# Attention on one Trainium2 core: values in native float32 on column halves, and the maximum's products on 64 rows each

## The chip, the cores and the metric

The kernel runs on the 8 cores of one Trainium2 chip, each core with one of 8 images. The metric is the device time of the slowest core in microseconds (us).

## The reference

Four layers on x (8, 128, 64, 64) in float32; the change lies in the first, attention over the N = 4096 pixels of an image with 64 inner channels:

```python
theta = einsum('kc,bcn->bkn', w_theta, xf)
phi = einsum('kc,bcn->bkn', w_phi, xf)
g = einsum('kc,bcn->bkn', w_g, xf)
attn = softmax(einsum('bkn,bkm->bnm', theta, phi), axis=-1)
y = einsum('bnm,bkm->bkn', attn, g)
out = einsum('ck,bkn->bcn', w_last, y).reshape(B, C, H, W) + x
```

Behind it come a spectral layer with a 3x3 convolution, a 3x3 convolution with resampling, and a layer of linear attention. They are not touched.

## The kernel before, in words

Opening rounds (`rounds`, eight of them, one per 512 pixels): TensorE projects x to phi (L344), theta (L337) and g (L350) in native float32. The other engines split each into a part rounded to float32r (high) and a rest (low): ScalarE copies the high parts (PhS, ThH, gA's first 64 columns, PhA), VectorE subtracts for PhS's lower 64 rows (L1108) and gA's second 64 columns (L1112), GpSimd for ThL (L1479). `firstpass` and `firstmax` already compute the row maxima of the first block.

Attention (`one`, called for NB = 8 blocks of BW = 512 queries; each has MC = 32 steps, one per tile of 128 keys; T = 32 j + i counts them). Each engine walks the same steps in an order written out by hand; only semaphores join them:

- TensorE in step T: `scores(T + 2)`, two float32r products into psS, a ring of NS = 3 banks: PhS by ThH on 128 rows (L400: high and low phi by high theta), PhA by ThL on 66 rows (L401: high phi by low theta, and two rows that take off the maximum). In odd steps `maxpass`, two products ThH by PhS on 128 rows (L373) for the row maximum of the block after, into the two banks of psA. Then `values(T - 3)`: gA by PH (L439, 128 columns: g high and low by the high exponentials) and gA by PL (L443, 64 columns), accumulated in psYH.
- ScalarE: two exponentials per step of the same bank, rounded to PH (L893) and full to E32 (L898); rings of 6.
- GpSimd: `low_part`, PL = E32 - PH (L1475).
- VectorE: `summed` adds every E32 tile into psSum for the softmax's denominator (L1172), and `maximum` reduces both banks of psA in even steps (L1135). psA is used once at a time: `maxpass` waits on a_used for the last reduction.

A block's result is saved by ScalarE in YH (L878), multiplied by wlast in `outputs` (L412, L413), scaled, turned in `back` (L421) and added to X within the block behind; `rows` (L394) brings the maxima into ThL's last rows. wlast holds the same weights for rows 0 to 63 and 64 to 127, so the two halves of YH are added there. In the last block there is no maximum; VectorE has the pads of the next layer (`padded1`) and `prepare` in its place. After it the 3x3 convolution starts (L489).

Four other lines serve the prediction as measures: L557, L566 and L551 in `magnitudes` (native float32: 128x128 by 512 columns; a 128x64 product of 512 columns into PSUM partitions 0 to 63; and small 128x64 products of 64 columns into partitions 64 to 127), L608 in `conv2` (float32r, full width), L310 in `keep_warm` (float32r, 128x128 by 512), L774 (native float32 on 64 rows), and L315 and L321 in `closing` (native float32, 512 columns). The order of issue in `magnitudes` is L551 (sixteen matmuls), L557, then L566 of the round before.

Of the kernel before, what the change touches and what calls it, by code (L numbers as in the profile page):

```python
# [7 lines left out]
N = H * W  # L8
CB = 64
BW = 512  # L10
# [5 lines left out]
PV_LAG = 3  # L16
# [8 lines left out]
NS, NE, NPH, NPL = 3, 6, 6, 6  # L25
# [70 lines left out]
def build(nc, T, out):  # L96
# [3 lines left out]
    with ctx:  # L100
# [50 lines left out]
        gA, at = place("gA", at, [128, MC, 2 * CB], f32r)  # L151
        PH, at = place("PH", at, [128, NPH, BW], f32r)
        PL, at = place("PL", at, [128, NPL, BW], f32r)
        E32, at = place("E32", at, [128, NE, BW])
        total, at = place("total", at, [128, BW])
# [6 lines left out]
        pads_at = at  # L162
# [66 lines left out]
        thH_done, phH_done, thL_done, phL_done, phA_done, g_done = [sem(n) for n in ("thH_done", "phH_done", "thL_done", "phL_done", "phA_done", "g_done")]  # L229
        a_ready, a_used, mx_ready, row_ready, row_written = [sem(n) for n in ("a_ready", "a_used", "mx_ready", "row_ready", "row_written")]  # L230
        s_ready, exp_done, ph_done, pl_done, pvH_done, pvL_done, yH_saved, z_ready, zs_done, zt_ready, x1_done = [sem(n) for n in ("s_ready", "exp_done", "ph_done", "pl_done", "pvH_done", "pvL_done", "yH_saved", "z_ready", "zs_done", "zt_ready", "x1_done")]
        sum_step = sem("sum_step")
# [3 lines left out]
        mx_step, rec_ready, gh_done = sem("mx_step"), sem("rec_ready"), sem("gh_done")  # L236
# [67 lines left out]

        @block.tensor
        def _(pe):
# [26 lines left out]
            def rounds():  # L333
# [5 lines left out]
                def phi(k):  # L339
                    pe.wait_ge(x_in[k], 16)  # L340
                    if k >= 2:
                        pe.wait_ge(phA_done, k - 1)
                        pe.wait_ge(phL_done, k - 1)
                    pe.matmul(psPh[k % 2], wph2[:, :], X[:, columns(k)], start=True, stop=True).then_inc(ph_ready, 1)  # L344
# [10 lines left out]
                for k in range(NB):  # L355
                    phi(k)
                    if k >= 1:
                        pe.wait_ge(phL_done, k)
# [7 lines left out]
                    gee(k)  # L366
                pe.wait_ge(phL_done, NB)
# [13 lines left out]
            def maxpass(j, s):  # L381
# [5 lines left out]
                maxproduct(j, s, psA[:, 0:BW])  # L387
                maxproduct(j, s + 1, psA[:, BW:2 * BW]).then_inc(a_ready, 1)
# [14 lines left out]
            def outputs(g, t):  # L403

                if t == 0:
                    pe.wait_ge(yH_saved, g + 1)
                    pe.wait_ge(sum_step, (g + 1) * MC)
# [17 lines left out]
            def values(T):  # L425
# [1176 lines left out]
```

## Time and profile before

| | us |
|---|---|
| median of the 2 runs shown | 758.5 (752.62 and 764.38) |
| the profiled execution | 752.61 |
| its span, slowest core (core 2) | 750.8 |
| spans of the other cores | 748.9 to 750.4 |
| granted TensorE clock, mean of each core | 0.986 to 0.990 |

The profile is of one execution, on the slowest core. Starts are measured; the end of a matmul is modelled and includes its way through the array, so matmuls overlap in it and the distance from start to start is what they cost. A native float32 matmul is recorded as two. In a group "xN" the first time is the start of the first, the second the time that the group covers.

### The profile page before, as it was taken

Reading aid. Unit: us, or ns where it says so; the run is one execution under the profiler, and the core shown is the slowest. Engines: PE = TensorE matmul, PEld = TensorE weight load, DVE = VectorE, ACT = ScalarE, POOL = GpSimd, SP = SyncE. Lnnn points to the kernel's source line nnn. Section 1 sums busy time; section 2 is a strip of 40 time slices with the busy share of each in tenths; the row PEclk is TensorE's granted clock in tenths of the full one; section 3 lists DMA queues with packets and bytes.
Section 4 is the critical chain, followed back from the end, with each engine's and each line's share of the span. In section 5 each row is a group of like instructions: output and inputs, shape, how many; then the busy total and the mean of one; then the engine's idle time right before and its main releaser. Section 6 shows DMA issues by size and latency. Waiting matters only on the chain.

```text
span 750.8 us, 12762 instructions; the slowest of 8 cores (748.9 to 750.8 us)
## 1 busy us (share of the span) xinstructions
PE 704.4 (94%) x4522; PEld 549.4 (73%) x4522; DVE 540.4 (72%) x917; ACT 478.8 (64%) x1011; POOL 399.1 (53%) x370
## 2 busy tenths in 40 slices
PE   6979999999999999999978998899999999999997
PEld 3546667676766667676656887658899899999973
DVE  3979989898998989897993532554532788874563
ACT  3768878787878778788762346674322777752224
POOL 3359999898998989899986300034000333310000
PEclk9999999999999999999988999999999999999999
DMA  7100000000000000000000000000000000000002
GB/s 196 32 0 1 0 1 1 0 2 1 0 1 1 1 1 0 1 2 0 2 0 1 1 1 2 1 1 1 1 1 1 2 3 2 2 2 1 2 1 112
DMA packets 6238, 7.17 MB, mean 10 GB/s; under 512 B 2199, under 2 KB 3872, under 8 KB 6176
## 3 DMA queue, kind: packets, MB, share of 16 engines
q1 hardware_dynamic: 6176, 6.36, 3.0%
q8 instruction: 36, 0.59, 0.3%
q14 instruction: 26, 0.21, 0.1%
HBM read 4.26 MB, written 2.10 MB: 8 GB/s over the span
## 4 chain that ended last, share of the span: by engine, by line
PE 65%; issue 14%; DVE 11%; ACT 7%; POOL 1%; DMA 1%; SPq 0%; DVEq 0%; ACTq 0%; POOLq 0%
PE banks L373 7%; PE banks L400 6%; PE banks L439 5%; PE banks L401 5%; PE banks L443 5%; DVE banks L1172 5%; PE banks L489 5%; PE banks L696 4%; PE banks L727 4%; DVE mx L1135 2%; ACT E L898 2%; PE banks L739 2%; DVE mx L1130 2%; PE banks L687 2%; ACT PH L893 1%
## 5 line engine op out<-in xcount | busy, mean ns | idle before, releaser
L1475 POOL TENSOR_TENSOR PL<-E,PH 128x512 fp32r<-128x512 f32 x256 | 325.1, 1309 | 27.6 <-ACT E L898 21.9
L1172 DVE TENSOR_TENSOR banks<-E,banks 128x512 f32<-128x512 f32 x240 | 165.9, 691 | 27.4 <-ACT E L898 18.8
L893 ACT ACTIVATE PH<-banks 128x512 fp32r<-128x512 f32 x256 | 157.9, 617 | 39.5 <-PE banks L401 38.8
L898 ACT ACTIVATE E<-banks 128x512 f32<-128x512 f32 x256 | 159.1, 622 | 0.0
L1135 DVE TENSOR_REDUCE mx<-banks 128x2 f32<-128x1024 f32 x112 | 136.7, 1220 | 2.9 <-PE banks L373 2.9
L400 PE MATMUL banks<-ThH,PhS 128*128 128x512 f32 x256 | 107.3, 419 | 6.2 <-ACT E L898 5.7
L443 PE MATMUL banks<-PL,gA 128*64 128x512 f32 x256 | 102.8, 402 | 4.1 <-POOL PL L1475 4.1
L373 PE MATMUL banks<-PhS,ThH 128*128 128x512 f32 x256 | 93.0, 439 | 12.0 <-DVE mx L1135 10.7
L401 PE MATMUL banks<-ThL,PhA 66*128 66x512 f32 x256 | 102.0, 399 | 0.0
L439 PE MATMUL banks<-PH,gA 128*128 128x512 f32 x256 | 101.6, 397 | 0.2 <-ACT YH L878 0.2
L1521 POOL CAST XgH<-XhH 66x132 fp32r<-66x132 f32 x64 | 26.4, 414 | 122.8 <-issue 65.9
L373 PEld LDWEIGHTS banks<-PhS,ThH 128*128 128x128 f32 x256 | 43.6, 190 | 49.0 <-DVE mx L1135 31.1
L400 PEld LDWEIGHTS banks<-ThH,PhS 128*128 128x128 f32 x256 | 48.7, 190 | 31.5 <-ACT E L898 12.4
L439 PEld LDWEIGHTS banks<-PH,gA 128*128 128x128 f32 x256 | 48.9, 191 | 12.2 <-ACT YH L878 0.7
L401 PEld LDWEIGHTS banks<-ThL,PhA 66*128 66x128 f32 x256 | 48.8, 191 | 8.5
L443 PEld LDWEIGHTS banks<-PL,gA 128*64 128x64 f32 x256 | 35.1, 137 | 19.5 <-POOL PL L1475 8.7
L1508 POOL TENSOR_TENSOR X_sb<-X_sb,rtv 64x512 f32<-64x512 f32 x8 | 10.5, 1316 | 64.0 <-ACT rtv L974 64.0
L696 PE MATMUL banks<-dnw_sb,Yt 128*69 128x64 f32 x512 | 43.5, 228 | 0.6 <-DVE Yt L1344 0.5
L1036 ACT ACTIVATE S1H<-banks 66x276 fp32r<-66x276 f32 x64 | 25.4, 397 | 21.6 <-PE banks L680 21.6
L696 PEld LDWEIGHTS banks<-dnw_sb,Yt 128*69 128x69 f32 x512 | 37.0, 142 | 2.5 <-DVE Yt L1344 1.0
L1300 DVE TENSOR_TENSOR XhL<-banks,XhH 66x384 fp32r<-66x384 f32 x22 | 12.0, 552 | 36.0 <-ACT XhH L999 36.0
L1344 DVE SCALAR_TENSOR_TENSOR Yt<-banks,Rl 128x276 f32<-128x276 f32 x64 | 28.5, 446 | 11.0 <-ACT Rl L1041 11.0
(245 smaller groups left out, 1396.7 us busy)
## 6 DMA issues: line engine op xcount, KB each, us to landing
X_sb<-x SPq DMA_DIRECT2D x8, 256.0 KB, 7.2
out<-oo SPq DMA_DIRECT2D x8, 256.0 KB, 2.0
w<-w SPq DMA_DIRECT2D x1, 576.0 KB, 9.0
w<-w SPq DMA_DIRECT2D x1, 288.0 KB, 8.3
wkvc_sb<-wkv SPq DMA_DIRECT2D x1, 128.0 KB
dnm_sb<-dnm SPq DMA_DIRECT2D x1, 69.0 KB
wlast_sb<-wlast SPq DMA_DIRECT2D x1, 65.0 KB
wth_sb<-wth SPq DMA_DIRECT2D x1, 64.0 KB, 2.1
```

The costliest lines, as they stand in the source:

```text
L373: return pe.matmul(to, ThH[:, j * BW + t * 128:j * BW + (t + 1) * 128], PhS[:, columns(k)], start=True, stop=True)
L400: pe.matmul(psS[T % NS][:, :], PhS[:, i * 128:(i + 1) * 128], ThH[:, blk], start=True, stop=False)
L401: pe.matmul(psS[T % NS][:, :], PhA[:, i * 128:(i + 1) * 128], ThL[:, blk], start=False, stop=True).then_inc(s_ready, 1)
L439: pe.matmul(psYH[:, :], gA[:, T % MC, :], PH[:, T % NPH, :], start=T % MC == 0, stop=T % MC == MC - 1).then_inc(pvH_done, 1)
L443: pe.matmul(psYH[0:CB, :], gA[:, T % MC, 0:CB], PL[:, T % NPL, :], start=False, stop=False).then_inc(pvL_done, 1)
L489: last = pe.matmul(to[:, y, x], w1s[:, t, :], part[:, shifted(y, 8 * r + DIL * ky), shifted(x, DIL * kx)], start=n == 0, stop=n == 2 * TAP ...
L696: last = pe.matmul(bank[6 + s][0:HK, (c * 2 + h) * W:(c * 2 + h + 1) * W], Yt[:, s, c * HU + h * HK:c * HU + (h + 1) * HK], dnw[:, :], sta ...
L893: act.activation(PH[:, T % NPH, :], psS[T % NS], ACT.Exp).then_inc(ph_done, 1)
L898: act.activation(E32[:, T % NE, :], psS[T % NS], ACT.Exp).then_inc(exp_done, 1)
L1135: v.reduce_max(mx8[:, j % 2, t:t + 2, k], psA[:, :].rearrange("p (t m) -> p t m", t=2), AX.X).then_inc(a_used, 1)
L1172: v.tensor_tensor(psSum[:, :], E32[:, T % NE, :], psSum[:, :], ALU.add).then_inc(sum_step, 1)
L1475: pool.tensor_tensor(PL[:, T % NPL, :], E32[:, T % NE, :], PH[:, T % NPH, :].bitcast(f32), ALU.subtract).then_inc(pl_done, 1)
```

## The change

- Values: one product per key tile in native float32, g32 (64 columns, not split) by E32. Two key tiles go together (`values(T - 2)` in even steps): the even one into partitions 0 to 63 of psYH, the odd one into 64 to 127. PH, PL, gA, `high`, `low` and `low_part` go, and with them one of the two exponentials.
- The denominator: VectorE adds the odd tiles (`summed`, psSum), GpSimd the even ones (`summed`, evens, in SBUF), and VectorE adds both once per block (`both`).
- The maximum: only the high parts, on 64 rows. The first product of a pair reads rows 0 to 63 (ThH by PhS), the second rows 64 to 127 (ThH's copy by PhD, a copy of phi's high part there).
- Rounds: ScalarE copies PhS (64 rows) and PhD (64 rows); PhA is copied from PhS by GpSimd; VectorE's difference for gA goes. E32's ring grows from 6 to 8.

```diff
@@ -22,7 +21,7 @@
-NS, NE, NPH, NPL = 3, 6, 6, 6
+NS, NE = 3, 8
 TAPS = 9
@@ -148,10 +147,10 @@
         PhA, at = place("PhA", at, [CB + 2, N], f32r)
-        gA, at = place("gA", at, [128, MC, 2 * CB], f32r)
-        PH, at = place("PH", at, [128, NPH, BW], f32r)
-        PL, at = place("PL", at, [128, NPL, BW], f32r)
+        PhD, at = place("PhD", at, [128, N], f32r)
+        g32, at = place("g32", at, [128, MC, CB])
         E32, at = place("E32", at, [128, NE, BW])
+        evens, at = place("evens", at, [128, BW])
         total, at = place("total", at, [128, BW])
@@ -302,6 +302,13 @@
+        def odd_steps(T):
+            return (T + 1) // 2
+
+        def even_steps(T):
+            j, i = divmod(T, MC)
+            return j * (MC // 2 - 1) + max(1, i // 2)
+
         @block.tensor
@@ -339,7 +346,7 @@
                     if k >= 2:
-                        pe.wait_ge(phA_done, k - 1)
+                        pe.wait_ge(phS_done, k - 1)
                         pe.wait_ge(phL_done, k - 1)
@@ -384,8 +393,10 @@
                     pe.wait_ge(a_used, ((j - 1) * MC + s) // 2)
-                maxproduct(j, s, psA[:, 0:BW])
-                maxproduct(j, s + 1, psA[:, BW:2 * BW]).then_inc(a_ready, 1)
+                k, t = divmod(s, 4)
+                at = j * BW + t * 128
+                pe.matmul(psA[:, 0:BW], ThH[0:CB, at:at + 128], PhS[0:CB, columns(k)], start=True, stop=True)
+                pe.matmul(psA[:, BW:2 * BW], ThH[CB:128, at + 128:at + 256], PhD[CB:128, columns(k)], start=True, stop=True).then_inc(a_ready, 1)
@@ -404,7 +415,7 @@
                     pe.wait_ge(yH_saved, g + 1)
-                    pe.wait_ge(sum_step, (g + 1) * MC)
+                    pe.wait_ge(total_done, g + 1)
                     pe.wait_ge(x1_done, g)
@@ -427,20 +438,10 @@
                     pe.wait_ge(yH_saved, j)
-                if i < MC - 1:
-                    high(T)
-                    low(T)
-                else:
-                    low(T)
-                    high(T)
-
-            def high(T):
-                pe.wait_ge(ph_done, T + 1)
-                pe.matmul(psYH[:, :], gA[:, T % MC, :], PH[:, T % NPH, :], start=T % MC == 0, stop=T % MC == MC - 1).then_inc(pvH_done, 1)
-
-            def low(T):
-                pe.wait_ge(pl_done, T + 1)
-                pe.matmul(psYH[0:CB, :], gA[:, T % MC, 0:CB], PL[:, T % NPL, :], start=False, stop=False).then_inc(pvL_done, 1)
+                pe.wait_ge(exp_done, T + 2)
+                for h in range(2):
+                    last = pe.matmul(psYH[h * CB:(h + 1) * CB, :], g32[:, i + h, :], E32[:, (T + h) % NE, :], start=i == 0, stop=i == MC - 2)
+                last.then_inc(pv_done, 1)
@@ -457,15 +458,14 @@
                         maxpass(*ahead(T + LEAD - 1))
-                    if T >= PV_LAG:
-                        values(T - PV_LAG)
+                    if T % 2 == 0 and T >= 2:
+                        values(T - 2)
                     if i in Z_STEPS and not is_first(j):
...
                 if is_last(j):
-                    for T in range(NB * MC - PV_LAG, NB * MC):
-                        values(T)
+                    values(NB * MC - 2)
@@ -845,12 +845,12 @@
                     act.wait_ge(ph_ready, k + 1)
-                    act.activation(PhS[:, columns(k)], psPh[k % 2], ACT.Copy).then_inc(phH_done, 1)
+                    act.activation(PhS[0:CB, columns(k)], psPh[k % 2][0:CB, :], ACT.Copy).then_inc(phS_done, 1)
+                    act.activation(PhD[CB:128, columns(k)], psPh[k % 2][CB:128, :], ACT.Copy).then_inc(phH_done, 1)
...
                     act.wait_ge(g_ready, k + 1)
-                    act.activation(gA[:, 4 * k:4 * k + 4, 0:CB], psG[:, 0:4 * CB].rearrange("p (s k) -> p s k", s=4), ACT.Copy).then_inc(gh_done, 1)
-                    act.activation(PhA[0:CB, columns(k)], psPh[k % 2][0:CB, :], ACT.Copy).then_inc(phA_done, 1)
+                    act.activation(g32[:, 4 * k:4 * k + 4, :], psG[:, 0:4 * CB].rearrange("p (s k) -> p s k", s=4), ACT.Copy).then_inc(g_done, 1)
@@ -887,14 +887,14 @@
                 act.wait_ge(s_ready, T + 1)
-                if T >= NPH:
-                    act.wait_ge(pvH_done, T - NPH + 1)
-                    act.wait_ge(pl_done, T - NPH + 1)
-                act.activation(PH[:, T % NPH, :], psS[T % NS], ACT.Exp).then_inc(ph_done, 1)
                 if T == NE - 2:
...
                 if T >= NE:
-                    act.wait_ge(sum_step, T - NE + 1)
+                    act.wait_ge(pv_done, (T - NE) // 2 + 1)
+                    if T % 2 == 1:
+                        act.wait_ge(odd_step, odd_steps(T - NE))
+                    else:
+                        act.wait_ge(even_step, even_steps(T - NE))
                 act.activation(E32[:, T % NE, :], psS[T % NS], ACT.Exp).then_inc(exp_done, 1)
@@ -1105,12 +1105,7 @@
                     v.wait_ge(phH_done, k + 1)
-                    v.tensor_tensor(PhS[CB:128, columns(k)], psPh[k % 2][CB:128, :], PhS[CB:128, columns(k)].bitcast(f32), ALU.subtract).then_inc(phL_done, 1)
-
-                def gee(k):
-                    v.wait_ge(gh_done, k + 1)
-                    v.tensor_tensor(gA[:, 4 * k:4 * k + 4, CB:2 * CB], psG[:, 0:4 * CB].rearrange("p (s k) -> p s k", s=4),
-                                    gA[:, 4 * k:4 * k + 4, 0:CB].bitcast(f32), ALU.subtract).then_inc(g_done, 1)
+                    v.tensor_tensor(PhS[CB:128, columns(k)], psPh[k % 2][CB:128, :], PhD[CB:128, columns(k)].bitcast(f32), ALU.subtract).then_inc(phL_done, 1)
@@ -1165,19 +1159,24 @@
                 v.wait_ge(exp_done, T + 1)
-                v.wait_ge(sum_step, T)
-                if i == 0:
-                    v.tensor_copy(psSum[:, :], E32[:, T % NE, :]).then_inc(sum_step, 1)
-                elif i < MC - 1:
-                    v.tensor_tensor(psSum[:, :], E32[:, T % NE, :], psSum[:, :], ALU.add).then_inc(sum_step, 1)
+                if i == 1:
+                    v.wait_ge(total_done, j)
+                    v.tensor_copy(psSum[:, :], E32[:, T % NE, :]).then_inc(odd_step, 1)
                 else:
-                    v.wait_ge(z_ready, 2 * j)
-                    v.tensor_tensor(total[:, :], E32[:, T % NE, :], psSum[:, :], ALU.add).then_inc(sum_step, 1)
+                    v.wait_ge(odd_step, odd_steps(T) - 1)
+                    v.tensor_tensor(psSum[:, :], E32[:, T % NE, :], psSum[:, :], ALU.add).then_inc(odd_step, 1)
+
+            def both(j):
+                v.wait_ge(odd_step, odd_steps(j * MC + MC - 1))
+                v.wait_ge(even_step, even_steps(j * MC + MC - 2))
+                v.wait_ge(z_ready, 2 * j)
+                v.tensor_tensor(total[:, :], evens[:, :], psSum[:, :], ALU.add).then_inc(total_done, 1)
...
                     T = j * MC + i
-                    summed(T)
+                    if i % 2 == 1:
+                        summed(T)
                     to, s = ahead(T + LEAD - 2)
@@ -1191,6 +1190,7 @@
                         padded1(PAD_STEPS.index(i))
+                both(j)
@@ -1467,12 +1467,20 @@
-            def low_part(T):
-
+            def summed(T):
+
+                j, i = divmod(T, MC)
                 pool.wait_ge(exp_done, T + 1)
-                if T >= NPL:
-                    pool.wait_ge(pvL_done, T - NPL + 1)
-                pool.tensor_tensor(PL[:, T % NPL, :], E32[:, T % NE, :], PH[:, T % NPH, :].bitcast(f32), ALU.subtract).then_inc(pl_done, 1)
+                if i == 2:
+                    pool.wait_ge(total_done, j)
+                    pool.tensor_tensor(evens[:, :], E32[:, (T - 2) % NE, :], E32[:, T % NE, :], ALU.add).then_inc(even_step, 1)
+                else:
+                    pool.wait_ge(even_step, even_steps(T) - 1)
+                    pool.tensor_tensor(evens[:, :], evens[:, :], E32[:, T % NE, :], ALU.add).then_inc(even_step, 1)
+
+            def phi(k):
+                pool.wait_ge(phS_done, k + 1)
+                pool.tensor_copy(PhA[0:CB, columns(k)], PhS[0:CB, columns(k)]).then_inc(phA_done, 1)
@@ -1481,17 +1489,20 @@
             for k in range(NB):
+                phi(k)
                 theta(k)
...
             for j in range(NB):
-                for T in range(j * MC, (j + 1) * MC):
-                    low_part(T)
+                for T in range(j * MC + 2, (j + 1) * MC, 2):
+                    summed(T)
                 if is_first(j):
...
                     zeros((PH1, PL1), DIL, zero1)
+            pool.wait_ge(even_step, even_steps(NB * MC - 2))
+            pool.wait_ge(total_done, NB)
             pool.wait_ge(c1_ready, 1)
```

## Rows read from the trace of the kernel before

**Rows 1.** The page, part 1: busy us (share of the span) xinstructions.
```profile
PE 704.4 (94%) x4522; PEld 549.4 (73%) x4522; DVE 540.4 (72%) x917; ACT 478.8 (64%) x1011; POOL 399.1 (53%) x370
```

**Rows 2.** Windows from one save of YH to the next: busy us (instructions), granted clock.
```profile
core 2: us, PE busy (x) PEld busy (x) DVE busy (x) ACT busy (x) POOL busy (x), PEclk, DMA share, GB/s
...
139.26:182.70 43.44, 41.93 (x189) 30.29 (x188) 39.99 (x55) 35.29 (x70) 40.10 (x32) 1.00 0.00 1
```

**Rows 3.** Groups by line, five blocks: busy us, mean ns | idle before, releaser.
```profile
L1475 POOL TENSOR_TENSOR PL<-E,PH 128x512 fp32r<-128x512 f32 x162 | 203.0, 1291 | 15.4 <-ACT E L898 11.5 <-PE banks L443 3.7
L1172 DVE TENSOR_TENSOR banks<-E,banks 128x512 f32<-128x512 f32 x150 | 103.7, 691 | 16.7 <-ACT E L898 11.9 <-DVE banks L1172 0.5
L1135 DVE TENSOR_REDUCE mx<-banks 128x2 f32<-128x1024 f32 x81 | 98.8, 1220 | 0.0
L898 ACT ACTIVATE E<-banks 128x512 f32<-128x512 f32 x160 | 98.4, 615 | 0.0
```

**Rows 4.** TensorE's timeline without waits: start us, us, engine line operation tiles.
```profile
197.97 0.39 PE L439 MATMUL banks<-PH,gA 128*128 128x512 f32 x1
198.20 0.40 PE L443 MATMUL banks<-PL,gA 128*64 128x512 f32 x1
198.43 0.39 PE L400 MATMUL banks<-ThH,PhS 128*128 128x512 f32 x1
```

**Rows 5.** TensorE's timeline, native float32 at the end.
```profile
738.55 1.02 PE L315 MATMUL banks<-X_sb,wph_sb 128*128 128x512 f32 x2
739.41 0.59 PE L321 MATMUL banks<-uu,o2t_sb 128*128 128x512 f32 x1
```

**Rows 6.** TensorE's timeline, the stage of magnitudes.
```profile
498.71 0.59 PE L557 MATMUL banks<-Fc,att_sb 128*128 128x512 f32 x1
499.24 0.64 PE L566 MATMUL banks<-sqv,pairsum_sb 128*64 128x512 f32 x1
499.24 0.68 PE L551 MATMUL banks<-ihdft_sb,U 128*64 128x64 f32 x8
499.72 0.59 PE L566 MATMUL banks<-sqv,pairsum_sb 128*64 128x512 f32 x1
499.76 0.63 PE L551 MATMUL banks<-ihdft_sb,U 128*64 128x64 f32 x8
500.32 1.13 PE L557 MATMUL banks<-Fc,att_sb 128*128 128x512 f32 x2
```

**Rows 7.** TensorE's timeline, from 64 columns back to full width.
```profile
510.40 0.59 PE L566 MATMUL banks<-sqv,pairsum_sb 128*64 128x512 f32 x1
510.92 0.45 PE L608 MATMUL banks<-PH,w3H_sb 128*128 128x396 f32 x1
```

**Rows 8.** TensorE's timeline, onto 64 rows and back.
```profile
730.03 0.40 PE L310 MATMUL banks<-w3H_sb 128*128 128x512 f32 x1
730.36 0.37 PE L774 MATMUL banks<-wq_sb,KVm_sb 64*128 64x128 f32 x1
...
730.68 0.38 PE L774 MATMUL banks<-wq_sb,KVm_sb 64*128 64x128 f32 x2
731.00 0.50 PE L310 MATMUL banks<-w3H_sb 128*128 128x512 f32 x1
```

**Rows 9.** TensorE's timeline, first scores after a return to full width.
```profile
130.81 0.50 PE L400 MATMUL banks<-ThH,PhS 128*128 128x512 f32 x1
131.15 0.40 PE L401 MATMUL banks<-ThL,PhA 66*128 66x512 f32 x1
```

**Rows 10.** Timeline of the opening rounds, VectorE.
```profile
37.28 0.42 DVE L1112 TENSOR_TENSOR gA<-banks,gA 128x256 fp32r<-128x256 f32 x1
...
41.15 0.42 DVE L1112 TENSOR_TENSOR gA<-banks,gA 128x256 fp32r<-128x256 f32 x1
```

**Rows 11.** TensorE's timeline at the end of attention.
```profile
393.11 0.40 PE L400 MATMUL banks<-ThH,PhS 128*128 128x512 f32 x1
...
400.61 0.63 PE L489 MATMUL banks<-PH,w1s_sb 128*128 128x512 f32 x1
```

More of the change, by code:

```diff
@@ L15 @@
 SAVE_STEP = 2
-PV_LAG = 3
 PREPARE_AT = 16
@@ L160, in build @@
         mxHL, at = place("mxHL", at, [128, 4, 2])
-        pads_at = at
+        pads_at = ARENA // 64 * 64 - 2 * (-(-HP1 * HP1 * 4 // 64) * 64)
+        assert at <= pads_at
         PH1, PL1_at = place("PH1", pads_at, [128, HP1, HP1], f32r)
@@ L228, in build @@
         th_ready, ph_ready, g_ready = sem("th_ready"), sem("ph_ready"), sem("g_ready")
-        thH_done, phH_done, thL_done, phL_done, phA_done, g_done = [sem(n) for n in ("thH_done", "phH_done", "thL_done", "phL_done", "phA_done", "g_done")]
+        thH_done, phS_done, phH_done, thL_done, phL_done, phA_done, g_done = [sem(n) for n in ("thH_done", "phS_done", "phH_done", "thL_done", "phL_done", "phA_done", "g_done")]
         a_ready, a_used, mx_ready, row_ready, row_written = [sem(n) for n in ("a_ready", "a_used", "mx_ready", "row_ready", "row_written")]
-        s_ready, exp_done, ph_done, pl_done, pvH_done, pvL_done, yH_saved, z_ready, zs_done, zt_ready, x1_done = [sem(n) for n in ("s_ready", "exp_done", "ph_done", "pl_done", "pvH_done", "pvL_done", "yH_saved", "z_ready", "zs_done", "zt_ready", "x1_done")]
-        sum_step = sem("sum_step")
+        s_ready, exp_done, pv_done, yH_saved, z_ready, zs_done, zt_ready, x1_done = [sem(n) for n in ("s_ready", "exp_done", "pv_done", "yH_saved", "z_ready", "zs_done", "zt_ready", "x1_done")]
+        odd_step, even_step, total_done = sem("odd_step"), sem("even_step"), sem("total_done")
         minus_set = sem("minus_set")
@@ L235, in build @@
         xr_padded, xg_padded = sem("xr_padded"), sem("xg_padded")
-        mx_step, rec_ready, gh_done = sem("mx_step"), sem("rec_ready"), sem("gh_done")
+        mx_step, rec_ready = sem("mx_step"), sem("rec_ready")
         names = """setup zero1 p1H_done p1L_done c1_ready c1_moved c1_summed f_done tr_ready tr_act tr_dve
@@ L357, in rounds @@
                     if k >= 1:
+                        pe.wait_ge(phS_done, k)
                         pe.wait_ge(phL_done, k)
@@ L366, in rounds @@
                     gee(k)
+                pe.wait_ge(phS_done, NB)
                 pe.wait_ge(phL_done, NB)
@@ L874, in save_high @@
             def save_high(g, j):
-                act.wait_ge(pvH_done, (g + 1) * MC)
+                act.wait_ge(pv_done, (g + 1) * MC // 2)
                 if not is_first(j):
@@ L1122, in rounds @@
                         firstmax(4 * k - 1)
-                    gee(k)
                 for s in range(MC - 4, MC):
```

## The prediction

> **What bounds the kernel now.** I read the page first, to see whether one engine is full over the whole span: TensorE is busy in 94% of it, but a busy matmul in this trace includes its pipelined tail, so that share alone proves nothing [rows 1]. Next came the table of windows, cut at the saves of YH, which come once in a block of attention. A block takes 43.45 us, and VectorE, GpSimd and TensorE are each busy for 40 to 42 us of it, ScalarE for 35 [rows 2]. Then the groups of instructions over five blocks say what fills them [rows 3]. Of one block (32 key tiles, 16 pairs) VectorE has 32 sums of 0.69 us and 16 maxima of 1.22 us, 41.6 us; GpSimd has 32 low parts of 1.29 us, 41.3 us. Last, TensorE's timeline, for starts and not for durations: where nothing is waited for, one 512-column product follows another at 0.23 to 0.24 us, though each is drawn 0.39 long [rows 4]. A pair of key tiles has ten such products, about 2.37 us, and a block's outputs, turns and rows add some 3.2 us, 0.2 per pair: 16 x 2.57 = 41.1 us. So three engines stand within 5% of each other at 43.45 us, and a change must lighten all three. I work in one unit from here, the pair of key tiles, 43.45 / 16 = 2.72 us now.
>
> **Engines that get lighter.** GpSimd does 15 sums a block in place of 32 low parts; at 1.29 us each, by the operation now there, 19.4 us. (A sum has the same three tiles; half or double that price, 10 to 39 us, still hides.) VectorE does 16 of the 32 sums, one final addition and the 16 maxima: 17 x 0.69 + 16 x 1.22 + some 1.6 of small ones = 33 us. ScalarE loses one of two exponentials: 32 x 0.62 + about 3 = 23 us. None sets a block above 33 us. The waits that are added (both counts of the sums, pv_done, total_done) are met well inside a block longer than that: the ring of E32 is 8 deep, GpSimd needs 1.29 us per 2.7, and behind `both` on VectorE, which waits for GpSimd's last sum, stand the next block's first sum and maximum, on an engine that has over 10 us of a block to spare. I cost them at nothing, at most 0.1 us per pair if the cover is thin.
>
> **TensorE, by starts.** Native float32 over 512 columns is recorded as two matmuls, the second 0.43 us after the first (a group of two is drawn 1.02 long, a single one 0.59), so the product is 0.86 us [rows 5]. Two of those on different column halves: the trace has this form. In the stage of magnitudes a 128x64 product of 512 columns (L566) fills columns 0 to 63 while sixteen small ones (L551) go to columns 64 to 127. The small ones start at 499.24 together with the first matmul of L566, before its second at 499.72, and the full-width L557 starts at 500.32: 1.08 us for both. One after the other they would take some 1.8, as eight small ones alone take 0.52 (499.24 to 499.76) and L566 0.86 [rows 6]. So the two halves do run side by side and independently, and a pair's values cost one time 0.86 us, against four products of 0.23 now. That part alone is even.
>
> The price is at the borders. From the last full-width matmul at 498.71 to L566 at 499.24 are 0.53 us where 0.43 are the rule, and L566's own second comes after 0.48: 0.10 us more to get in, and 0.05 for weights of 64 columns that nothing hides [rows 6]. Out of it, L608 starts 0.52 after L566's second, again 0.10 over [rows 7]. Onto 64 rows: from L310 at 730.03 to L774 at 730.36 are 0.33 us, 0.10 over 0.23; back, from the fourth L774 (0.11 after the third; so 730.80) to L310 at 731.00 are 0.20, 0.09 over [rows 8]. After a return, the first full-width product holds the next one off by 0.34 us (130.81 to 131.15) in place of 0.23: 0.11 us of a 128-column weight load in the open [rows 9]. In the present loop there is no border: L443 writes 64 columns too, as float32r, and the next starts at the usual 0.23 [rows 4].
>
> The Trainium skill says the same thing in "TensorEngine Tiling (Array Packing)", Key Properties: changing the tiling mode, not merely the tile, drains the engine, while tiles of one mode work independently. It speaks against this change, and the trace agrees, with 0.09 to 0.10 us a drain.
>
> The new loop crosses four borders per pair, because scores of full width stand between values and maximum each time. From start to start: last score to values 0.32 (0.21 of columns and the border's 0.10); first to second half of the passes 0.48; values to score 0.53; score to score 0.34; score to maximum 0.33; maximum, both halves beside each other, to score 0.11 + 0.21 + 0.10 = 0.42; score to score 0.34. That is 2.76 us, and 0.2 of outputs, turns and rows as now: 2.96 us per pair, 47.3 us a block, with TensorE alone the bound. The maximum on 64 rows side by side is in no row here; below, the cost is bounded by no border at all and by full serial work, and I take beside each other with borders, by the nearest rows, L774's border and L566's concurrency.
>
> **The sum.** Blocks 0 to 6: 7 x (47.3 - 43.45) = +27 us, and +1.4 us if a tenth of the 2 us a block that TensorE now loses to its near equals stays. The last block has no maximum, so two borders go: 0.32 + 0.48 + 0.53 + 0.34 + 2 x 0.23 = 2.13, plus 0.15 of outputs and turns, 2.28 us per pair, 36.5 us; VectorE's pads and preparations, which fill that block now, may hold it to some 38, an estimate: -5.5 us. After the last score (393.11) TensorE waits for GpSimd's low parts until the convolution starts at 400.61 [rows 11]; now an exponential (0.62), the semaphores and one pair of values (1.4) stand there, about 3.2 us: -4.3 us. In the opening rounds VectorE drops gA's difference, 0.42 us of a round of 3.87, and ScalarE keeps its five copies (PhD's comes for PhA's, which goes to GpSimd and is wanted only by the first scores) [rows 10]; the first rounds wait for DMA, and I take 5 rounds x 0.4: -2 us (0 to -3). Everything behind attention is the same code. The profiled execution took 752.6 us (750.8 of span and 1.8 around it): 752.6 + 27 + 1.4 - 5.5 - 4.3 - 2 = 769.2, and I say 770 us. The median shown, 758.5, is of two runs 12 us apart; my sum stands on the lower one.
>
> **The rivals.** (a) *Borders cost nothing here.* Then TensorE has 0.92 + 0.86 + 0.23 + 0.2 = 2.21 us per pair, 35.4 a block, VectorE 33; at 36.5 a block and 36 in the last, -49 - 7 - 4.3 - 2 = -62: 690 us. For it: three engines are relieved at once. Against: every border in the trace costs the same. If the border's 0.10 stays and only the weights are hidden, 0.37 us less per pair, 2.59, gives 41.4 a block and 726 us. (b) *The 64-row products run at full width*, one after the other and without borders, as the 64-column float32r ones do now: so the 0.33 + 0.42 + 0.34 around the maximum become four starts of 0.23: 2.80 per pair, 44.8 a block, +9.5 + 1.4 - 11.8: 752 us. For it: L443; against: the second one's rows are 64 to 127, and L774 shows a border. (c) *Row halves with borders, but not beside each other*: 0.23 more per pair, 51 us a block: 795 us. (d) *Values not beside each other*: one more pass, 0.43 per pair, makes 128 x 0.43 = 55 us more, 824 us; two passes more, 879 us. Against it are rows 6.
>
> By a sentence of the Trainium skill, "TensorE: Matmul & The Clock Gate", Part 3, matmuls start and end strictly in program order, which is the first case of (d), as the second half would have to wait for the first half's second pass. The trace disagrees: L551's first eight start ahead of L566's second, which stands before them in the program.
>
> **Chances.** My forecast 0.53; (a) with both forms 0.17; (b) 0.13; (c) 0.12; (d) 0.05. What this kernel's measurement can tell from no change is about 2%, 15 us. Of my forecast's share, which spreads some 8 us either way, I put 0.28 above 768 and 0.25 below. Slower: 0.28 + 0.12 + 0.05 = 0.45; within 2%: 0.25 + 0.13 = 0.38; faster: 0.17. The range runs from 745 to 798, which leaves out (a) and (d), 0.22; the likeliest case alone is 761 to 779.
>
> **What would show it.** In the profile after: a block (save of YH to save of YH) of 47 us; VectorE busy for 33 of it and GpSimd for 20; values' four records starting in two pairs at the same time, 0.48 apart; 0.5 us from the second ones to the next score, and 0.34 between the two scores behind; the two maxima starting within 0.02 us of each other, 0.33 behind a score. The forecast is wrong if a block is under 43 us, if the first score behind a border holds the next off by 0.23 and not 0.34, or if TensorE idles for VectorE or GpSimd.

## The result, and the profile after

The changed kernel takes 771.45 us (median of 11 executions; the profiled one 765.72) against 752.81 (median of 10): the ratio is 1.0234, 95% interval 1.0198 to 1.0271. It is slower; whether by 2%, the interval leaves open. Executions in which a die ran at a lower clock are left out of all ratios; for that reason e4 below is told by the spans of four cores, and e6 by the two executions without it.

The profile shows three engines relieved and the kernel no faster for it. First the page, part 1 (busy us, share of the span, instructions) and the granted clock of part 2, in tenths, 9 for 90% or more:

```profile
PE 737.5 (97%) x4522; PEld 455.7 (60%) x4522; DVE 460.3 (60%) x789; ACT 368.1 (48%) x755; POOL 232.4 (30%) x242
...
PEclk9989999999999999999999999999999999999999
```

TensorE's share has gone from 94% [rows 1] to 97%, GpSimd's from 53% to 30%. Next the windows between two saves of YH, which answer to [rows 2], and the last block:

```profile
core 7: us, PE busy (x) PEld busy (x) DVE busy (x) ACT busy (x) POOL busy (x), PEclk, DMA share, GB/s
145.03:192.47 47.44, 47.44 (x189) 18.41 (x190) 31.30 (x40) 21.34 (x39) 19.14 (x16) 1.00 0.00 1
...
380.57:415.30 34.73, 34.73 (x143) 15.16 (x144) 26.20 (x51) 17.65 (x34) 19.16 (x15) 1.00 0.00 1
```

A block takes 47.44 us in place of 43.44. VectorE is busy for 31.3 of it (40.0 before), ScalarE for 21.3 (35.3), GpSimd for 19.1 (40.1); TensorE is never without an instruction. The groups over five blocks, beside [rows 3], confirm that no single operation of the others has become dearer:

```profile
L1129 DVE TENSOR_REDUCE mx<-banks 128x2 f32<-128x1024 f32 x80 | 98.1, 1226 | 76.4 <-PE banks L399 76.4
L898 ACT ACTIVATE E<-banks 128x512 f32<-128x512 f32 x160 | 95.6, 598 | 118.6 <-PE banks L412 113.6 <-DVE banks L1167 4.3
L1479 POOL TENSOR_TENSOR evens<-evens,E 128x512 f32<-128x512 f32 x70 | 89.3, 1276 | 120.1 <-ACT E L898 120.1
...
L1167 DVE TENSOR_TENSOR banks<-E,banks 128x512 f32<-128x512 f32 x75 | 51.5, 686 | 0.0
```

GpSimd's sum takes 1.28 us, as its low part did, and the idle times behind the bars are 76, 119 and 120 us, at whose end stands TensorE, directly or behind ScalarE. What TensorE does shows only in its starts. One pair of key tiles, TensorE's timeline (start, length, line):

```profile
206.10 1.08 PE L443 MATMUL banks<-E,g 128*64 128x512 f32 x4
207.11 0.50 PE L411 MATMUL banks<-ThH,PhS 128*128 128x512 f32 x1
207.45 0.40 PE L412 MATMUL banks<-ThL,PhA 66*128 66x512 f32 x1
207.78 0.49 PE L398 MATMUL banks<-PhS,ThH 64*128 64x512 f32 x1
207.78 0.50 PE L399 MATMUL banks<-PhD,ThH 64*128 64x512 f32 x1
208.21 0.50 PE L411 MATMUL banks<-ThH,PhS 128*128 128x512 f32 x1
208.55 0.39 PE L412 MATMUL banks<-ThL,PhA 66*128 66x512 f32 x1
208.87 0.65 PE L443 MATMUL banks<-E,g 128*64 128x512 f32 x2
```

The starts have to be subtracted. From values to values there are 2.77 us: 1.01 for the four records of the values and their exit (drawn as one group of four over 1.08, where four float32 passes in a row would take 1.7), 0.34 to the second score, 0.33 to the maximum, whose two halves start in the same hundredth, 0.43 to the next score, 0.34, and 0.32 back to the values. There are four score products of 0.23 among them; each border around them costs what the rows of the other stages had shown [rows 6 to 9].

### The profile page after: what moved, and what is told of

Its sections match the earlier page's. It is cut to its first block, busy times and chain, and to the rows that moved or that the text cites. A ratio compares the mean times of both kernels' runs of the same rounds, so it can differ in the third digit from the quotient of the medians.

```text
span 763.9 us, 12005 instructions; the slowest of 8 cores (761.2 to 763.9 us)
## 1 busy us (share of the span) xinstructions
PE 737.5 (97%) x4522; PEld 455.7 (60%) x4522; DVE 460.3 (60%) x789; ACT 368.1 (48%) x755; POOL 232.4 (30%) x242
## 4 chain that ended last, share of the span: by engine, by line
PE 82%; issue 10%; ACT 3%; DVE 3%; DMA 1%; POOL 0%; SPq 0%
PE banks L443 17%; PE banks L411 13%; PE banks L412 8%; PE banks L398 6%; PE banks L489 4%; PE banks L696 4%; PE banks L727 4%; PE banks L423 2%; PE banks L739 2%; PE banks L687 1%; DVE mx L1124 1%; PE banks L511 1%; PE banks L678 1%; PE banks L351 1%; PE banks L679 1%
## 5 line engine op out<-in xcount | busy, mean ns | idle before, releaser
L1479 POOL TENSOR_TENSOR evens<-evens,E 128x512 f32<-128x512 f32 x112 | 143.3, 1279 | 180.8 <-ACT E L898 180.8
L443 PE MATMUL banks<-E,g 128*64 128x512 f32 x512 | 138.8, 621 | 0.0
L1167 DVE TENSOR_TENSOR banks<-E,banks 128x512 f32<-128x512 f32 x120 | 82.4, 687 | 10.3 <-ACT E L898 10.2
L398 PE MATMUL banks<-PhS,ThH 64*128 64x512 f32 x112 | 55.7, 498 | 1.3 <-DVE mx L1129 1.3
L399 PE MATMUL banks<-PhD,ThH 64*128 64x512 f32 x112 | 56.1, 501 | 0.0
L443 PEld LDWEIGHTS banks<-E,g 128*64 128x64 f32 x512 | 25.5, 135 | 47.4 <-ACT E L898 31.5
L412 PEld LDWEIGHTS banks<-ThL,PhA 66*128 66x128 f32 x256 | 49.3, 192 | 0.9
L398 PEld LDWEIGHTS banks<-PhS,ThH 64*128 64x128 f32 x112 | 20.6, 184 | 42.6 <-issue 40.6
L608 PE MATMUL banks<-PH,w3H_sb 128*128 128x384 f32 (+3 forms) x99 | 36.0, 364 | 0.0
L608 PE MATMUL banks<-PH,w3L_sb 128*128 128x384 f32 (+3 forms) x99 | 33.9, 342 | 0.0
L608 PE MATMUL banks<-PL,w3H_sb 128*128 128x384 f32 (+3 forms) x99 | 33.9, 342 | 0.0
```

Of the source, the lines that this page charges most:

```text
L398: pe.matmul(psA[:, 0:BW], ThH[0:CB, at:at + 128], PhS[0:CB, columns(k)], start=True, stop=True)
L399: pe.matmul(psA[:, BW:2 * BW], ThH[CB:128, at + 128:at + 256], PhD[CB:128, columns(k)], start=True, stop=True).then_inc(a_ready, 1)
L412: pe.matmul(psS[T % NS][:, :], PhA[:, i * 128:(i + 1) * 128], ThL[:, blk], start=False, stop=True).then_inc(s_ready, 1)
L443: last = pe.matmul(psYH[h * CB:(h + 1) * CB, :], g32[:, i + h, :], E32[:, (T + h) % NE, :], start=i == 0, stop=i == MC - 2)
L608: last = pe.matmul(to[:, y, x], wt[:, 3 * ky + kx, :], part[:, shifted(y, CROWS * r + ky), shifted(x, kx)], start=n == 0, stop=n == 3 * TA ...
L1167: v.tensor_tensor(psSum[:, :], E32[:, T % NE, :], psSum[:, :], ALU.add).then_inc(odd_step, 1)
```

## The experiments

All ratios are against the kernel before on the same chip. "Block" is the time from one save of YH to the next in the middle of attention, the same on all eight cores to 0.1 us where the granted clock is 1.00.

| run | edit, on the changed kernel unless said | block us | kernel us | ratio, interval |
|---|---|---|---|---|
| before | | 43.44 | 752.8 | 1 |
| after | | 47.44 | 771.45 | 1.0234, 1.0198 to 1.0271 |
| e1 | values alone, maximum at full width | 45.19 | 750.6 | 0.996, 0.9943 to 0.9977 |
| e5 | maximum alone, on the kernel before | 44.81 | 764.8 | 1.0163, 1.0141 to 1.0185 |
| e2 | maximum directly behind the values | 44.87 | 748.5 | 0.9933, 0.9908 to 0.9958 |
| e6 | e2, outputs ahead of the values | 44.07 | 740.8 and 743.9 | none |
| e3 | values on one column half | 59.33 | 863.9, one execution | none |
| e4 | maximum on one row half | 51.12 | four cores' spans 787.0 to 789.7 | none |
| f | five idle products more ahead of block 0 | 47.44 | 764.5 | 1.0161, 1.014 to 1.0181 |
| g4 | e1, values by four tiles | 46.40 | 756.4 to 758.6 | 1.0067, 1.0049 to 1.0085 |
| g4b | g4, maxima spaced | 43.2 | 735.95 | 0.9774, 0.9759 to 0.979 |

**e1: the values' change alone.**

```diff
-                pe.matmul(psA[:, 0:BW], ThH[0:CB, at:at + 128], PhS[0:CB, columns(k)], start=True, stop=True)
-                pe.matmul(psA[:, BW:2 * BW], ThH[CB:128, at + 128:at + 256], PhD[CB:128, columns(k)], start=True, stop=True).then_inc(a_ready, 1)
+                maxproduct(j, s, psA[:, 0:BW])
+                maxproduct(j, s + 1, psA[:, BW:2 * BW]).then_inc(a_ready, 1)
```

> The changed kernel with the maximum's two products back at full width on 128 rows (high and low phi), one after the other; the values' change stays. Theory (borders between the array's modes are what costs): the 0.33 + 0.42 + 0.33 us around the maximum become four starts of 0.23, so a pair of key tiles falls from 2.96 to 2.81 us, a block from 47.4 to 44.9 us, the kernel by 7 x 2.5 = 17 us to about 753, ratio to the kernel before 1.00. Rival (the 64-row products do save their half, and the loss lies in the values alone): each pair gets 0.24 us longer, a block 51 us, the kernel 798 us. Rival (another engine than TensorE sets the block): no change, 47.4 us a block.

Measured: the block 45.19 us, the time 750.6. The maximum costs a pass more of the array and the block gets 2.25 us shorter. The rival that the row halves save what they promise is out by 6 us a block; so is the rival of another engine, as the others are as idle as before:

```profile
93.20:138.39 45.19, 45.19 (x189) 22.68 (x188) 31.30 (x40) 21.34 (x39) 19.21 (x16) 1.00 0.00 1
```

**e2: the same matmuls, one border fewer.** The call of `maxpass` moves ahead of `scores` in its step:

```diff
+                    if T % 2 == 1 and not is_last(j) and ahead(T + LEAD - 1)[0] < NB:
+                        maxpass(*ahead(T + LEAD - 1))
                     if i + NS - 1 < MC or not is_last(j):
...
                         scores(T + NS - 1)
-                    if T % 2 == 1 and not is_last(j) and ahead(T + LEAD - 1)[0] < NB:
-                        maxpass(*ahead(T + LEAD - 1))
```

> The changed kernel with the maximum issued ahead of the scores of its step, so that it stands directly behind the values: the same matmuls, three borders a pair in place of four. Theory (borders): values to maximum 0.52, maximum to score 0.42, then 0.34, 0.23, 0.23 between scores, 0.33 + 0.48 for the values: 2.55 in place of 2.76 us, a block 44.1 us in place of 47.4, the kernel 23 us faster than the changed one, about 747, ratio 0.99. Rival (the time is in the matmuls themselves, not between them): no change, 47.4 us a block. Rival (the reduction of the maximum on VectorE is waited for once the order is tighter): a block between the two, with waits of the maximum's products for VectorE in the table of waits.

Measured: 44.87 us a block, ratio 0.9933. Nothing was taken out of the array's work; 2.57 us a block came from the order alone. TensorE's timeline:

```profile
201.93 1.08 PE L443 MATMUL banks<-E,g 128*64 128x512 f32 x4
202.94 0.50 PE L398 MATMUL banks<-PhS,ThH 64*128 64x512 f32 x1
...
203.37 0.50 PE L411 MATMUL banks<-ThH,PhS 128*128 128x512 f32 x1
203.71 0.40 PE L412 MATMUL banks<-ThL,PhA 66*128 66x512 f32 x1
203.94 0.40 PE L411 MATMUL banks<-ThH,PhS 128*128 128x512 f32 x1
204.18 0.39 PE L412 MATMUL banks<-ThL,PhA 66*128 66x512 f32 x1
204.50 1.08 PE L443 MATMUL banks<-E,g 128*64 128x512 f32 x4
205.50 0.49 PE L423 MATMUL banks<-wlast_sb,YH 128*128 128x130 f32 x2
205.83 0.28 PE L424 MATMUL banks<-ones_sb,total 128*128 128x2 f32 x2
206.04 0.50 PE L398 MATMUL banks<-PhS,ThH 64*128 64x512 f32 x1
```

A pair without outputs takes 2.57 us (201.93 to 204.50), as was worked out (2.55). Behind the values of 204.50 stand outputs, and a border lies on either side of them. Whether the missing 0.8 us a block are those borders or waits for VectorE (the third theory) was left to e6.

**e6: outputs at full width, beside the scores.** `outputs` is called ahead of `values` in its step, on top of e2.

```diff
+                    if i in Z_STEPS and not is_first(j):
+                        outputs(j - 1, Z_STEPS.index(i))
                     if T % 2 == 0 and T >= 2:
                         values(T - 2)
-                    if i in Z_STEPS and not is_first(j):
-                        outputs(j - 1, Z_STEPS.index(i))
```

> As the run with the maximum directly behind the values, and the outputs of the block before ahead of the values in their step in place of behind them, so that they stand next to the scores at full width. That run's block took 44.87 us where 44.1 were worked out; its pairs without outputs took 2.57. Theory (the 0.8 us are borders that the outputs make between values and maximum): four borders of 0.10 and their open weight loads of 0.11 go, a block of 44.0 to 44.2, the kernel 5 us faster than that one, about 742. Rival (they are waits for VectorE's reduction): a block unchanged at 44.9.

Measured: 44.07 us a block, as worked out, and 740.76 us in the profiled execution, 743.88 in another. The waits theory is out for this loop. The table of waits says the same: over five blocks on core 0 the weight loads of the maximum stand behind VectorE's reduction for 37.3 us, 46 times, in e2 and in e6 alike, while the block is 0.8 us shorter in e6. Those waits cost the block nothing.

**e3 and e4: do the halves run beside each other?** e3 puts the odd tile on columns 0 to 63 as well; the sum over both halves of psYH, formed in `outputs`, stays the same.

```diff
-                    last = pe.matmul(psYH[h * CB:(h + 1) * CB, :], g32[:, i + h, :], ...)
+                    half = h if i in (0, MC - 2) else 0
+                    last = pe.matmul(psYH[half * CB:(half + 1) * CB, :], g32[:, i + h, :], ...)
```

> The changed kernel with both tiles' values on columns 0 to 63, except the first and the last pair of a block: the same number of matmuls and borders, nothing beside each other. Theory (the column halves run beside each other): 0.86 us more per pair, 14 of 16 pairs in 8 blocks, 112 x 0.86 = +96 us, about 862. Rival (they ran one after the other anyway): no change.

Measured: 863.9 us, the block 59.33: 11.9 more, 0.85 us for each of 14 pairs. In e4 the second product reads rows 0 to 63:

```diff
-ThH[CB:128, at + 128:at + 256], PhD[CB:128, columns(k)]
+ThH[0:CB, at + 128:at + 256], PhS[0:CB, columns(k)]
```

> The changed kernel with both of the maximum's products on rows 0 to 63 (the second reads ThH's and PhS's upper copies' twins there): the same borders, the two products one after the other. Theory (the row halves run beside each other and save one product): +0.21 to 0.23 us per pair, 112 pairs, +25 us, about 791 to 796. Rival (they did not run beside each other): no change.

Measured: the block 51.12, 3.68 more, 0.23 us a pair. Two of its cores had the half clock of run f too, at the start, and two a mean clock of 0.96; the other four cores' spans are 787.0 to 789.7, against 761 to 764 of the changed kernel, +26. TensorE's timeline of e4 shows the halves one after the other, where they shared a start above:

```profile
199.68 0.50 PE L398 MATMUL banks<-PhS,ThH 64*128 64x512 f32 x1
200.02 0.39 PE L399 MATMUL banks<-PhS,ThH 64*128 64x512 f32 x1
200.34 0.50 PE L411 MATMUL banks<-ThH,PhS 128*128 128x512 f32 x1
```

So both kinds of halves do in the changed kernel what they were meant to do. The array's work fell by one 0.23 us pass a pair, and values cost 0.86 for 0.92. It is the rest that grew.

**e5: the maximum's change alone, on the kernel before.** The rows edit of e1 in reverse. PhD lies where the next layer's pads will be, so that GpSimd zeroes these behind block 6; ScalarE copies PhD in the rounds, behind phL_done.

```diff
-                maxproduct(j, s, psA[:, 0:BW])
-                maxproduct(j, s + 1, psA[:, BW:2 * BW]).then_inc(a_ready, 1)
+                pe.matmul(psA[:, 0:BW], ThH[0:CB, at:at + 128], PhS[0:CB, columns(k)], start=True, stop=True)
+                pe.matmul(psA[:, BW:2 * BW], ThH[CB:128, at + 128:at + 256], PhD[CB:128, columns(k)], start=True, stop=True).then_inc(a_ready, 1)
...
+                    act.wait_ge(phL_done, k + 1)
+                    act.activation(PhD[CB:128, columns(k)], psPh[k % 2][CB:128, :], ACT.Copy).then_inc(phA_done, 1)
...
-                if is_first(j):
+                if j == NB - 2:
                     pool.wait_ge(wL_done, 1)
+                    pool.wait_ge(a_ready, (NB - 1) * MC // 2)
```

> The kernel before with the maximum's change alone: two products on 64 rows each; the values stay float32r in four products. PhD has its own memory, so the zeroing of the next layer's pads by GpSimd moves from block 0 to behind block 6, and ScalarE makes one more copy in each opening round. Theory (borders): around the maximum four starts of 0.23 become 0.33 + 0.42 + 0.34, so TensorE's own work rises by 0.16 us a pair, 2.6 us a block, to 43.7, a little over the 43.45 that a block now takes with its near equals: a block of 44 to 46, the kernel at 757 to 770. Rival (the halves beside each other save 0.23 us a pair): TensorE falls to 38 us a block, VectorE and GpSimd hold it at 42 to 43: 745 to 752.

Measured: 44.81 us a block, ratio 1.0163. The rows make the loop slower by themselves, 1.4 us a block where TensorE's work alone would grow by 2.6; TensorE had some 2 us of waiting in a block before, and part of it is used up. Alone, values bring -0.4% and the maximum +1.6%; both together +2.3%, of which the next run takes 0.7. The 1.6% is more than the blocks make: the profiled execution has cores at a granted clock of 0.50 behind the start of the loop here too. Core 0 is one from 47 to 64 us and spans 763.0; core 3, at full clock there, spans 755.9.

**f: the granted clock ahead of block 0.**

```diff
                     maxpass(1, s)
+                    if s == 2:
+                        keep_warm(psYH, 5)
```

> The changed kernel with five more idle products between the second and the third of the maxima that are made ahead of block 0, where TensorE stands for 1.3 us at 46 us. Theory (the granted clock): in most executions of the changed kernel one core is about 8 us later than the others at a lower mean clock (769.7 against 761), and the profile shows the half clock only between 48 and 55 us of the span; if that gap ahead of it lets the clock fall, the slowest core comes down to 762 and the median from 771.5 to 764 to 767. Rival (the later core has another cause, in a later stage): median unchanged at 771.

Measured: median 764.5 in place of 771.45, with the slowest core at 762.3 to 762.7 in the three executions of the ratio. The spans of the changed kernel's cores are 761 to 764 or 769.5 and more; in 6 of the 11 executions the slowest core is of the later kind, at 769.5 to 770.4, and the slowest core makes the time. No core of the later kind is in the changed kernel's trace; its cores there are at half until 55 us of the span at most. By their mean clock of 0.986 the later ones lack 1.4% of 770 us, which would be some 20 us at half clock (an estimate). The windows behind the gap (busy by engine, then the granted clock), core 7 and core 0 of the changed kernel, core 1 of e4, core 0 of e5 and core 5 of f:

```profile
50.00:55.00 5.00, 5.00 (x12) 1.65 (x11) 1.83 (x2) 1.79 (x3) 2.53 (x2) 0.50 0.01 2
```

```profile
50.00:55.00 5.00, 5.00 (x20) 1.69 (x19) 3.42 (x4) 2.42 (x5) 2.81 (x3) 1.00 0.01 2
```

```profile
50.00:60.00 10.00, 10.00 (x21) 3.92 (x21) 3.90 (x5) 2.96 (x5) 2.53 (x2) 0.50 0.00 1
60.00:70.00 10.00, 10.00 (x20) 3.31 (x16) 2.94 (x4) 1.82 (x4) 2.53 (x2) 0.50 0.00 0
70.00:80.00 10.00, 10.00 (x30) 3.57 (x30) 4.66 (x7) 3.58 (x6) 3.81 (x3) 0.86 0.01 2
```

```profile
50.00:60.00 10.00, 10.00 (x24) 5.62 (x23) 6.14 (x8) 5.58 (x11) 5.92 (x5) 0.50 0.00 0
```

```profile
50.00:55.00 5.00, 5.00 (x21) 2.38 (x20) 3.39 (x5) 2.14 (x4) 2.54 (x2) 1.00 0.00 2
```

On core 7 TensorE had idled for 1.3 us, until VectorE's reduction; in f the idle products stand there:

```profile
47.26 0.50 PE L398 MATMUL banks<-PhS,ThH 64*128 64x512 f32 x1 [1.32 <-DVE mx L1129]
```

Core 7 runs at half, 1.2 GHz, from 50 to 55 us and gets 12 matmuls into them, where core 0, back at 2.4 GHz by 50, gets 20. Core 1 of e4 is at half from 50 to about 73, with TensorE never idle, and its span is 797.1 against 787 to 790. The kernel before has the same gap of 1.3 us. Its core 2 has a granted clock of 1.00 in the window from 50 to 55, but core 6 is at half behind the gap:

```profile
46.98 1.22 PE L373 MATMUL banks<-PhS,ThH 128*128 128x512 f32 x2 [1.32 <-DVE mx L1135]
```

```profile
47.00:50.00 3.00, 3.00 (x7) 2.42 (x8) 2.29 (x3) 0.00 (x0) 1.19 (x1) 0.50 0.00 0
```

So the gap can cost the clock in the old loop too. What differs is how long it stays down. In the traces of the kernel before, e1, g4 and g4b, whose maximum is at full width, no core is at half in the loop's first blocks past 52.4 us. With the maximum on row halves some core is, until 55 in the changed kernel, 59 in e2, 62 in e3, 64 in e5 and 73 in e4 (not in e6, 51, nor in f). Each of these is one execution, and why it is so was not tested.

**g4 and g4b: borders shared.** e1 with the values of four tiles in every fourth step and a ring of 12:

```diff
-NS, NE = 3, 8
+NS, NE = 3, 12
...
-                    if T % 2 == 0 and T >= 2:
-                        values(T - 2)
+                    if T % 4 == 0 and T >= 4:
+                        for U in range(T - 4, T, 2):
+                            values(U)
```

The last four tiles of the last block go together as well.

> The maximum at full width as in the run of the values alone, and the values of four key tiles together in every fourth step (ring of E32 12 deep): the same matmuls, two borders in four steps in place of four. Theory (borders): 0.36 us less per four steps, 2.9 us a block off 45.2, 42.3 us, and 3 us off the last block: 728 us, ratio 0.968, if VectorE keeps pace. Second theory (VectorE is waited for): between the two maxima that no values separate TensorE has only 1.39 us of work, and a reduction takes 1.22 and its way 0.3 to 0.4, more where a sum stands ahead of it: up to 0.9 us of waiting in four steps, and a block of 42.3 to 49; the table of waits shows the maximum's products behind VectorE.

Measured: 46.40 us a block, worse than e1's 45.19 and far from 42.3. The first theory alone is wrong here; the second says why. The table of waits of core 0 over five blocks (who waited for whom, us, times, longest):

```profile
PEld banks L382 <- DVE mx L1129: 27.4, 40, 0.8
...
PE banks L382 <- DVE mx L1129: 10.4, 30, 0.4
```

and the timeline, in which the second maximum comes 0.78 us after the score ahead of it, not 0.23:

```profile
201.56 0.39 PE L410 MATMUL banks<-ThL,PhA 66*128 66x512 f32 x1
202.34 0.73 PE L382 MATMUL banks<-PhS,ThH 128*128 128x512 f32 x2 [0.39 <-DVE mx L1129]
202.90 0.40 PE L409 MATMUL banks<-ThH,PhS 128*128 128x512 f32 x1
203.14 0.40 PE L410 MATMUL banks<-ThL,PhA 66*128 66x512 f32 x1
203.47 1.94 PE L441 MATMUL banks<-E,g 128*64 128x512 f32 x8
205.34 0.50 PE L409 MATMUL banks<-ThH,PhS 128*128 128x512 f32 x1
```

The eight records of four tiles' values start at 203.47 and the next score at 205.34: 1.87 us, one border pair for both. psA is a single buffer, and its reduction of 1.22 us now has only four scores over it. In one block of core 0 five of the eight second maxima start 0.55 us late, three 0.1 to 0.3, and each has 0.34 us in place of 0.23 between its two products; together that is 4.1 us, the whole distance to 42.3. In g4b every second maximum moves one step ahead, behind the values:

```diff
-                    if T % 2 == 1 and not is_last(j) and ahead(T + LEAD - 1)[0] < NB:
+                    if T % 4 == 3 and ahead(T + LEAD - 1)[0] < NB:
                         maxpass(*ahead(T + LEAD - 1))
...
                             values(U)
+                    if T % 4 == 0 and ahead(T + LEAD)[0] < NB:
+                        maxpass(*ahead(T + LEAD))
```

> As the run before it, with every second maximum issued one step earlier, directly behind the four tiles' values, so that 1.85 us of TensorE's work stand between any two maxima. If VectorE was waited for there, this one is the faster of the two by what it waited: a block of 42.3 us, 728 us, ratio 0.968. If borders alone set both, they are equal.

> The run of the values by four, balanced, once more in five rounds: ratio 0.975 to 0.980, 734 to 736 us, if the first interval holds.

Measured: 43.2 us a block, 3.2 less than g4, and 735.95 us; ratio 0.9774 in both series. It is faster than both kernels. The 0.9 us a block over what was worked out are what is left of the same wait (core 0, five blocks):

```profile
PEld banks L382 <- DVE mx L1131: 13.3, 31, 0.8
```

Such a row does not say by itself what TensorE lost, as e2 and e6 have shown. The starts do: in one block of core 0, five of the eight maxima that follow a score come 0.05 to 0.09 us late, and each has 0.34 in place of 0.23 us between its two products, 0.9 us in all.

A block is now back at what it took before the change. The gain is in the last block, which has no maximum and runs 33.6 us (46.2 before), and behind it.

## Why the prediction was right, and where it was not

- **TensorE alone would set the block, at 47.3 us:** 47.44 on every core. The seven starts of a pair came to 2.77 for 2.76. TensorE is busy for all of a block, so the 1.4 us put aside for waits were not needed. Blocks 0 to 6 together cost 28.1 us more, from the first score to the save of block 6 (core 7 against core 2 before), for 28.4 forecast. That they agree is in part luck. Block 0 took 53.2 us from the first score to its save on core 7, but 50.2 on core 4, which was never at half clock there, and 49.3 in the kernel before: so it grew by 0.9 us where the sum had 3.85, and the half clock of run f added 3.0.
- **Both kinds of halves run beside each other, and four borders per pair eat the gain:** shown by e3 and e4 (0.85 and 0.23 us when the halves are given up) and by e1, e2 and e6 (borders removed without changing the work). The two prices of a border, 0.10 us and the open weight load, were taken from other stages' rows and fit without a correction. How each border divides between the two was read from starts, not tested apart.
- **Rival (a), borders cost nothing:** out. Its premise, that three relieved engines must show, was true, and they showed as idle time. **(b)**, no border for 64 float32r rows, and **(c)**, borders without the two halves beside each other: out by the timeline after and e4. **(d)** out by e3.
- **The opening rounds, -2 us:** the first score moved from 46.5 us of the span (core 2 before) to 44.35 (core 7), -2.2; over all eight cores the mean moved by -1.4, inside the 0 to -3 that were given:

```profile
44.35 0.47 PE L411 MATMUL banks<-ThH,PhS 128*128 128x512 f32 x1 [0.34 <-ACT ThL L872]
```

- **Behind the last score, -4.3 us:** the convolution starts 2.5 us after it (7.5 before [rows 11]), -5.0. The stretch is one exponential, the values of two pairs in one group, and a border; in TensorE's timeline:

```profile
412.66 0.50 PE L411 MATMUL banks<-ThH,PhS 128*128 128x512 f32 x1
...
413.32 1.94 PE L443 MATMUL banks<-E,g 128*64 128x512 f32 x8
415.19 0.51 PE L489 MATMUL banks<-PH,w1s_sb 128*128 128x512 f32 x1
```

- **The last block, -5.5 us:** the term that was mis-sized most inside attention. From the save of block 6 to that of block 7 were 46.2 us and are 34.7, -11.5, of which -5.0 are the stretch above: -6.5. I had let VectorE's pads and preparations hold the block to 38 us by adding up their durations; VectorE is busy for 26.2 of 34.7 and holds nothing. I also had not read that the last block of before ran at a granted clock of 0.89 in its window; now it is 1.00. The rows speak against the clock as the cause of the gain. The first is the kernel before; the other two are cores 3 and 5 of e5, whose last block has the exponentials and low parts of before (and GpSimd's zeroing of the pads besides), at 0.95 and 0.88:

```profile
354.65:400.85 46.20, 36.20 (x139) 23.75 (x138) 40.65 (x64) 30.66 (x63) 42.03 (x31) 0.89 0.00 1
```

```profile
360.17:405.98 45.81, 36.39 (x139) 21.09 (x138) 40.27 (x64) 31.02 (x63) 44.61 (x32) 0.95 0.00 1
```

```profile
362.19:407.94 45.75, 37.62 (x139) 23.44 (x138) 40.20 (x64) 31.09 (x63) 44.55 (x32) 0.88 0.00 1
```

The block is as long at the lower clock. GpSimd is busy for 42.0 of the 46.2 us before and for 19.2 of 34.7 after; that its low parts held the block is the likeliest reading, not tested by itself.
- **Behind attention, 0:** -1.3 us on the profiled cores (350.0 to 348.6 from the last save to the end). The code is the same, the clock is not: the kernel before has a granted clock of 0.50 from 397.6 to 404.4 us on core 2, the changed one 1.00. The same twelfth matmul of the convolution starts 3.66 us behind the first before [rows 11] and 2.18 behind it now, 1.5 us earlier:

```profile
404.27 0.47 PE L489 MATMUL banks<-PL,w1s_sb 128*128 128x496 f32 x1
```

```profile
417.37 0.40 PE L489 MATMUL banks<-PL,w1s_sb 128*128 128x496 f32 x1
```

- **What no step had:** the granted clock, at half at the start of block 0 in the changed kernel and at the end of attention in the one before. The profiled execution, 765.72, is 3.5 us below my sum of 769.2 (0.3 of blocks, 0.2 of rounds, 0.7, 1.0 and 1.3 us of the three terms above), and the median is 2.2 us above it. Too little gain at the end and up to 8 us of clock at the start have opposite signs; that the median came so close is in part their doing. With the half clock at the start removed (f) the change costs 1.6%; the kernel before keeps its own.

By the Trainium skill, "TensorEngine Tiling (Array Packing)", Key Properties, a change of tiling mode drains the engine. The runs agree, with some 0.10 us more from start to start at each border, for column halves in native float32 and for row halves in float32r. By the Trainium skill, "TensorE: Matmul & The Clock Gate", Part 3, matmuls start strictly in program order. Counted by the program's own matmuls, the starts in these traces are in order: the second column half starts 0.01 us behind the first. Counted by the two records of each, they are not, as the second half's first record (206.11) stands ahead of the first half's second (206.58), and so the four fit in 1.01 us to the next score. The prediction's disagreement with the page, read from L551 and L566, is one between records in the same way.

## What to carry to other kernels

Count the places where TensorE's stream changes between full width, column halves and row halves, and price each as it measured here, at 0.1 us plus the first weight load behind it (0.05 for 64 columns, 0.11 for 128): a half-array trick must save more than its two borders, and 0.23 us of one product does not pay for 0.4. Group the work of one mode, and then look again at the buffers that the even spacing had served, since a single-buffered reduction can take back more than the borders gave. An engine made idle is worth nothing until the one that bounds the loop is shorter, too.

## What was not expected of the hardware

The granted clock fell to half at the start of the loop on some cores and not on others, in the same execution and with the same instructions: spans of 761 and 769.7 us at mean clocks of 0.997 and 0.986. On core 1 of e4 it stayed at 0.50 from 50 to 70 us although TensorE was busy throughout, in a loop of halves with four borders per pair, and on core 0 of e5 from 50 to 60 with only the maximum in halves. Five idle products in a gap of 1.3 us removed it from all eight cores of the trace of f.
